# Decoder block on eight cores: the member indices of the expert stage computed on GpSimd instead of VectorE

## The chip, the cores and the metric

The kernel runs on the 8 cores of one Trainium2 chip. Each core does the same program on its own 512 of the 4096 rows (batch 4, half a sequence each), so there is no exchange between cores. The metric is the device time in microseconds (us) of the slowest core; a lower one is better.

## The reference, cut to what matters

The block adds three layers to x (4 x 1024 x 256) in turn: self-attention with relative positions, cross-attention, and a layer of product-key experts. The change lies in the third:

```python
def _L0_ffn_ref(x, norm_w, wq, keys, expert_down, expert_up):
    HEADS, DIM_KEY, K, NUM_KEYS = 8, 128, 16, 64
    x_norm = x * rsqrt(mean(x * x, -1) + EPS) * norm_w
    q = (x_norm @ wq).reshape(B, T, HEADS, 2, DIM_KEY)
    sim = einsum('bthpd,hkpd->pbthk', q, keys)
    s1, i1 = top_k(sim[0], K)              # 16 of 64 keys, per token and head
    s2, i2 = top_k(sim[1], K)
    all_idx    = i1[..., :, None] * NUM_KEYS + i2[..., None, :]
    all_scores = s1[..., :, None] + s2[..., None, :]
    final_scores, pk = top_k(all_scores, K)          # 16 of the 256 pairs
    final_idx = take_along_axis(all_idx, pk)
    hidden = gelu(einsum('btd,bthkd->bthk', x_norm, expert_down[final_idx]))
    return einsum('bthk,bthkd->btd', hidden * relu(final_scores), expert_up[final_idx])
```

## The kernel before, in words

A core's 512 rows are four tiles of 128 tokens, tokens on the partitions. Self-attention and cross-attention take about the first 419 us; then `experts` runs the expert stage, one block in which TensorE (PE), ScalarE (ACT), VectorE (DVE), GpSimd (POOL) and SyncE each run a list of instructions written out by hand, held together by semaphores. All 4096 experts are computed densely and weighted by a table that is zero but for the picked ones. For each tile t = 0 to 3:

- TensorE makes the key scores (`key_scores`, L1388); ScalarE copies them to `sim`, which lies in `g_ctx` (L1464, `copy_scores(t + 1)`, behind the first GELU of tile t). There is one `sim`, one `top` and one `topi` for all tiles.
- VectorE picks the best 16 of 64 keys for each of 16 groups (8 heads x 2 sides). `best_keys` finds the first eight (MAX8, L609); `positions_of_best` finds where they stand and blanks them (FIND_INDEX8 L616, MATCH_REPLACE8 L617, one pair for each group); `next_keys` (L624) and `positions_of_next` (L630) do the same for the next eight. L1531 then copies the positions to `f_topf`.
- `pair_sums` and `best_sums` (L642 to L651) sum the candidate pairs, 80 for each head instead of 256, in `cand`; `ranks_of_pairs` finds the 16 best and their positions in the list of 80 (L669, L670, L673, L676), and then turns each position c into the ranks of its two members with ten instructions on 128 x 128 elements (L680 to L689): row rank a = max(c/8 - 1, 0) + e, column rank b = c - 8 (c/8) - e + (8 where c/8 is 1), e = max(c - 72, 0). They are all VectorE's; five of them wait for an earlier one's semaphore. The result is `f_ab`, in bf16, reordered from by-head to by-rank.
- `look_up(t)` (L1539, L1543) compares the ranks with 0 to 15 and multiplies by `topf`, and L1544 writes the scores; with this `pick_ready` rises. TensorE sums and transposes (`pick_transposes`, L1410, L1411), ScalarE copies (L1471 to L1473), and `one_hots(t)` waits for these copies. The storage of the eight 128-wide columns of `f_cf` is also that of `eq[0]`, the first output of `look_up`.
- `one_hots(t)` (L1557 to L1571) makes the one-hot tables `f_colw` and `f_rowhot`. TensorE multiplies them to the weights (`weights(t)`, L1424), ScalarE copies these to `f_wd` (L1488), and GpSimd multiplies in the GELU values, eight instructions on 128 x 512 elements for each of the tiles 0 to 2 (`product(t)`, L1618); for tile 3 VectorE does both at once (L1581). TensorE's `result(t)` (L1438) gives the output. ScalarE's first GELU of tile t + 1 (L1480) waits for the whole product of tile t.

The order on VectorE for tile t is: `total(t - 2)`, `positions(t)` with the rest of the groups, `pair_sums`, `best_sums`, `ranks_of_pairs`, `look_up(t)`, then of the next tile `first_keys(t + 1)` (a wait for `sim_copied`, then L609) and `positions_of_best` of the first `EARLY` = 10 groups, and `one_hots(t)`. For tile 0 what comes before `ranks_of_pairs` is done in the cross-attention stage. TensorE's order for tile t is `hidden(t, 0..7)` (L1398), with `pick_transposes(t)` behind the last group (behind the fourth in tile 0), `key_scores(t + 2)`, `result(t - 1)`, `weights(t)`.

`then(ins)` is VectorE waiting for its own instruction's semaphore. `carry=True` adds a one-element memset.

Of the kernel before, what the change touches and what calls it, by code (L numbers as in the profile page):

```python
# [7 lines left out]
ALU = mybir.AluOpType  # L8
# [5 lines left out]
U32 = mybir.dt.uint32  # L14
# [11 lines left out]
QTILES = NQ // P  # L26
HALF = 512
FH, NK = 8, 64
GS = 2 * FH
LOW = -3e38  # L30
FK = 16

NP0, NP1, NP2 = FK, 7 * 8, 8
# [572 lines left out]
def best_keys(nc, top, sim):  # L606

    for g in range(GS):
        last = nc.vector.max(top[:, g, 0:8], sim[:, g, :])  # L609
    return last  # L610


def positions_of_best(nc, top, topi, sim, groups=range(GS)):

    for g in groups:
        nc.vector.max_index(topi[:, g, 0:8], top[:, g, 0:8], sim[:, g, :])  # L616
        last = nc.vector.match_replace(sim[:, g, :], top[:, g, 0:8], sim[:, g, :], LOW)  # L617
    return last


def next_keys(nc, top, sim):

    for g in range(GS):
        last = nc.vector.max(top[:, g, 8:16], sim[:, g, :])  # L624
    return last
# [8 lines left out]
def pair_sums(nc, top, cand):  # L634

    def wide(v, n):

        return v.unsqueeze(3).to_broadcast([P, v.shape[1], v.shape[2], n])

    pairs = top.rearrange("p (h s) k -> p h s k", s=2)  # L640
    s1, s2 = pairs[:, :, 0, :], pairs[:, :, 1, :]
    nc.vector.tensor_tensor(cand[:, :, 0:NP0], s1[:, :, 0:1].to_broadcast([P, FH, FK]), s2, ALU.add)  # L642
    nc.vector.tensor_tensor(cand[:, :, NP0:NP0 + NP1].rearrange("p h (a b) -> p h a b", b=8), wide(s1[:, :, 1:8], 8),
                            s2[:, :, 0:8].unsqueeze(2).to_broadcast([P, FH, 7, 8]), ALU.add)
    return nc.vector.tensor_tensor(cand[:, :, NP0 + NP1:NP], s1[:, :, 8:16], s2[:, :, 0:1].to_broadcast([P, FH, 8]), ALU.add)


def best_sums(nc, cand, val):

    for h in range(FH):  # L650
        last = nc.vector.max(val[:, h, 0:8], cand[:, h, :])  # L651
    return last


def ranks_of_pairs(nc, then, cand, val, cf, ab):

    TT, TS, STT = nc.vector.tensor_tensor, nc.vector.tensor_scalar, nc.vector.scalar_tensor_tensor
    ci, cg = cf[:, 6, :].bitcast(U32), cf[:, 7, :].bitcast(U32)

    def by_rank(v):  # L660

        return v.rearrange("p (k h) -> p h k", h=FH)

    def by_head(v):
        return v.rearrange("p (h k) -> p h k", k=FK)

    civ = by_head(ci)
    for h in range(FH):
        nc.vector.max_index(civ[:, h, 0:8], val[:, h, 0:8], cand[:, h, :])  # L669
        last = nc.vector.match_replace(cand[:, h, :], val[:, h, 0:8], cand[:, h, :], LOW)  # L670
    then(last, carry=True)
    for h in range(FH):
        last = nc.vector.max(val[:, h, 8:16], cand[:, h, :])  # L673
    then(last, carry=True)
    for h in range(FH):
        last = nc.vector.max_index(civ[:, h, 8:16], val[:, h, 8:16], cand[:, h, :])  # L676
    then(last)

    c_f, g_f, e_f, g1, lo, g8, be = (cf[:, n, :] for n in range(7))
    nc.vector.tensor_copy(c_f, ci)  # L680
    then(TS(cg, ci, 3, None, ALU.logical_shift_right))
    then(nc.vector.tensor_copy(g_f, cg))
    TS(e_f, c_f, -float(NP0 + NP1), 0.0, ALU.add, ALU.max)
    TS(g1, g_f, -1.0, 0.0, ALU.add, ALU.max)
    TS(g8, g_f, 1.0, 8.0, ALU.is_equal, ALU.mult)
    then(STT(out=lo, in0=g_f, scalar=-8.0, in1=c_f, op0=ALU.mult, op1=ALU.add))
    TT(by_rank(ab[:, 0, :]), by_head(g1), by_head(e_f), ALU.add)
    then(TT(be, lo, e_f, ALU.subtract))
    then(TT(by_rank(ab[:, 1, :]), by_head(be), by_head(g8), ALU.add))  # L689


def cross_attention(nc, a, consts, ident, w, mask8, x1, ctx_all, xrT, km, sim, top, topi, cand, val, prefetch):
# [604 lines left out]
def experts(nc, ident, iota, steps2, x2, xrT, out, km, dn, up, tables_in, room, sim, top, topi, cand, val):  # L1297
# [5 lines left out]
    with ExitStack() as ctx:  # L1303
        def sb(name, shape, dt=F32):
            return ctx.enter_context(nc.sbuf_tensor(name, shape, dt))

        def sem(name):
            return ctx.enter_context(nc.semaphore(name))
# [7 lines left out]
        cf = sb("f_cf", [P, 8, FH * K])  # L1316
        ab = sb("f_ab", [P, 2, FH * K], BF16)
# [36 lines left out]
        w_ready = sem("f_w_ready")  # L1354
        w_copied = sem("f_w_copied")
        gw_ready = sem("f_gw_ready")
        y_ready = sem("f_y_ready")
        y_done = sem("f_y_done")


        NH, NW = NC // 4, P // 16
        EARLY = 10
        WPARTS = 3
        TH = 4

# [7 lines left out]
        @block.sync  # L1373
        def _(sp):
            for t in range(QTILES):
                sp.wait_ge(y_done, t + 1)
                sp.dma_start(out[t * P:(t + 1) * P, :], y[:, :]).then_inc(y_out, 16)
            sp.wait_ge(y_out, QTILES * 16)
# [124 lines left out]
        def _(dve):  # L1503
            TT, TS, STT = nc.vector.tensor_tensor, nc.vector.tensor_scalar, nc.vector.scalar_tensor_tensor
# [6 lines left out]
            def then(ins, carry=False):  # L1511

                steps[0] += 1
                ins.then_inc(chain, 1)
                dve.wait_ge(chain, steps[0])
                if carry:
                    nc.vector.memset(spare[:, :], 0.0)

            def first_keys(t):
                dve.wait_ge(sim_copied, t * 2)  # L1520
                nc.vector.memset(spare[:, :], 0.0)
                then(best_keys(nc, top, sim), carry=True)

            def positions(t):

                if t > 0:
                    then(positions_of_best(nc, top, topi, sim, range(EARLY, GS)), carry=True)
                    then(next_keys(nc, top, sim), carry=True)
                    positions_of_next(nc, top, topi, sim).then_inc(sim_used, 1)
                    dve.wait_ge(sim_used, t)  # L1530
                nc.vector.tensor_copy(topf[:, :, :, :].rearrange("p s k h -> p h s k"), topi.rearrange("p (h s) k -> p h s k", s=2))  # L1531

            def look_up(t):

                if t > 0:

                    dve.wait_ge(pickT_copied, 2 * t)
                for side in range(2):
                    last = TT(eq[side], ab[:, side:side + 1, :].to_broadcast([P, K, FH * K]), iota[:, 0:K, :], ALU.is_equal)  # L1539
                then(last)  # L1540
                for side in range(2):
                    eqr = eq[side].rearrange("p j (k h) -> p j k h", h=FH)
                    TT(eqr, eqr, topf[:, side, :, :].unsqueeze(2).to_broadcast([P, K, K, FH]), ALU.mult)  # L1543
                TS(by_rank(score[:, :]), val[:, :, :], 0.0, None, ALU.max).then_inc(pick_ready, 1)  # L1544
# [39 lines left out]
            def total(t):  # L1584
                if t > 0:

                    dve.wait_ge(y_out, t * 16)
                dve.wait_ge(y_ready, t + 1)
                TT(y[:, :], ps_y[:, 0:D], x2[:, t, :], ALU.add).then_inc(y_done, 1)
# [3 lines left out]
            for t in range(QTILES):  # L1593
                if t >= 2:
                    total(t - 2)
                positions(t)
                if t > 0:

                    then(pair_sums(nc, top, cand), carry=True)
                    then(best_sums(nc, cand, val), carry=True)  # L1600
                ranks_of_pairs(nc, then, cand, val, cf, ab)
                look_up(t)
                if t + 1 < QTILES:
                    first_keys(t + 1)
                    positions_of_best(nc, top, topi, sim, range(EARLY))
                one_hots(t)
            total(QTILES - 2)
            product(QTILES - 1)
# [2 lines left out]
        @block.gpsimd  # L1611
        def _(pool):
            def product(t):
                pool.wait_ge(gel_done, t * NH + NH)
                for g in range(NW):
                    pool.wait_ge(w_copied, t * NW + g + 1)
                    toks = slice(g * P // NW, (g + 1) * P // NW)
                    nc.gpsimd.tensor_tensor(wd[:, :, toks], gel[:, :, toks], wd[:, :, toks], ALU.mult).then_inc(gw_ready, 1)  # L1618

            for t in range(QTILES):  # L1620
                if t > 0:
                    product(t - 1)

def build(nc, a, out):
# [4 lines left out]
    with ExitStack() as held:  # L1632
# [90 lines left out]
        def load_experts(sp):  # L1723
            loads = ((iotas[:, :], a["f_iota"]), (dn[:, :, :], chunks(a["f_dnT"])), (up[:, :, :], a["f_up"]))
            assert len(loads) == TABLES
            for dst, src in loads:
                sp.dma_start(dst, src).then_inc(tables_in, 16)

        cross_attention(nc, a, consts, ident, w, mask8, x1, ctx_all, xrT, km, sim, top[:, :, :], topi[:, :, :],
                        cand, val, load_experts)  # L1730
        experts(nc, ident, iota, steps2, x1, xrT, out, km, dn, up, tables_in, room[:, :], sim, top[:, :, :], topi[:, :, :],
                cand, val)

# [72 lines left out]
```

## Time and profile before

| | us |
|---|---|
| time, median of 3 runs (646.58 to 662.46) | 647.29 |
| the profiled execution's own time | 646.85 |
| its span on the slowest core, core 7 (first to last instruction) | 645.1 |
| spans of the eight cores | 639.3 to 645.1 |
| the expert stage in that span | 419.1 to 645.1 |
| busy in the whole span: PE, DVE, ACT, POOL | 535.5, 509.5, 300.2, 154.3 |

The profile is of one execution. Its span leaves out what lies before the first and behind the last instruction; that is 646.85 - 645.1 = 1.75 us here. The times in the rows below count from the start of the span of core 7. Each row of a timeline gives its start, its length, engine, line, operation, output and inputs by name, shapes and a count; brackets hold the idle time before it and what ended it.

### The profile page before, as it was taken

What the parts mean: (1) busy time and instruction counts of PE and PEld (TensorE: products, weight loads), DVE (VectorE), ACT (ScalarE), POOL (GpSimd) and SP (SyncE); (2) the same over time, 40 slices, a digit from 0 to 9 for tenths busy, and PEclk for the clock granted to TensorE, in tenths of its full rate; (3) what the DMA queues carried; (4) which work ended last, traced back from release to release, by engine and by line L of the source; (5) the groups of instructions that cost most, each with busy time, mean ns of one, the idle gap of its engine ahead of it and who ended that gap; (6) DMA issues with size and microseconds to landing.
All of it is one profiled execution on the core that took longest, in us unless ns stands there. A gap on an engine that the chain in (4) does not pass through costs nothing. (4 is left out here: it accounts for less than half of the span.)

```text
span 645.1 us, 11599 instructions; the slowest of 8 cores (639.3 to 645.1 us)
## 1 busy us (share of the span) xinstructions
PE 535.5 (83%) x4310; PEld 450.3 (70%) x4310; DVE 509.5 (79%) x1631; ACT 300.2 (47%) x533; POOL 154.3 (24%) x156
## 2 busy tenths in 40 slices
PE   1680589999999999999867999587878996986968
PEld 0350468888788878888645987365876995886867
DVE  3650488888888988898667756899999999996970
ACT  1130487888788788888624342221530340241000
POOL 2331334333333333333025000000710330250000
PEclk9995699999999999999998878589888997997979
DMA  7252111221211211100049500000000000000000
GB/s 174 84 196 86 47 48 47 67 85 67 67 40 38 72 39 41 39 27 13 1 136 355 230 1 2 0 2 1 4 1 2 11 3 1 3 10 1 1 11 8
DMA packets 17864, 33.22 MB, mean 51 GB/s; under 512 B 3472, under 2 KB 11408, under 8 KB 17424
## 3 DMA queue, kind: packets, MB, share of 16 engines
q1 hardware_dynamic: 17808, 32.48, 15.3%
q8 instruction: 34, 0.56, 0.4%
q14 instruction: 22, 0.18, 0.1%
HBM read 27.24 MB, written 5.24 MB: 50 GB/s over the span
## 5 line engine op out<-in xcount | busy, mean ns | idle before, releaser
L412 PE MATMUL b_ps_s<-g_trig_r,b_uv 128*128 128x512 f32 x384 | 113.7, 405 | 6.4 <-DMA g_ks<-k_s 6.4
L533 DVE CUSTOM_DVE_ANT_0 b_sx<-b_ps_s,b_odd 128x512 f32<-128x512 f32 x128 | 83.2, 687 | 36.1 <-ACT b_odd L476 27.1
L493 ACT CAST b_pT<-b_ps_t 128x512 fp32r<-128x512 f32 x128 | 68.9, 591 | 31.4 <-PE b_ps_t L423 31.1
L566 DVE TENSOR_TENSOR b_pT<-b_ps_t,b_pT 128x512 fp32r<-128x512 f32 x128 | 81.8, 680 | 1.7 <-ACT b_pT L493 1.7
L1618 POOL TENSOR_TENSOR f_wd<-g_room,f_wd 128x512 f32<-128x512 f32 x24 | 38.5, 1644 | 179.0 <-ACT f_wd L1488 179.0
L412 PEld LDWEIGHTS b_ps_s<-g_trig_r,b_uv 128*128 128x128 f32 x384 | 68.3, 191 | 17.9 <-DMA g_ks<-k_s 6.7
L484 ACT ACTIVATE b_probs<-b_sx,b_nmax 128x1024 f32<-128x1024 f32 x64 | 73.9, 1155 | 12.6 <-DVE b_nmax L537 12.2
L435 PE MATMUL b_ps_o<-b_pT,g_vr 128*128 128x512 f32 x256 | 71.1, 403 | 1.9 <-DVE b_pT L566 1.6
L423 PE MATMUL b_ps_t<-g_ident,b_probs 128*128 128x128 f32 x512 | 66.7, 273 | 4.1 <-ACT b_probs L484 4.1
L423 PEld LDWEIGHTS b_ps_t<-g_ident,b_probs 128*128 128x128 f32 x512 | 59.1, 140 | 14.9 <-ACT b_probs L484 7.5
L1398 PE MATMUL f_ps_h<-g_xrT,g_dn 128*128 128x128 f32 x512 | 60.7, 281 | 6.0 <-ACT g_room L1480 6.0
L1398 PEld LDWEIGHTS f_ps_h<-g_xrT,g_dn 128*128 128x128 f32 x512 | 59.5, 196 | 7.1 <-ACT g_room L1480 6.6
L1438 PE MATMUL f_ps_y<-g_up,f_wd 128*128 128x256 f32 x256 | 58.7, 392 | 1.4 <-DVE f_wd L1581 1.4
L435 PEld LDWEIGHTS b_ps_o<-b_pT,g_vr 128*128 128x128 f32 x256 | 48.2, 192 | 15.9 <-DVE b_pT L566 5.6
L1438 PEld LDWEIGHTS f_ps_y<-g_up,f_wd 128*128 128x128 f32 x256 | 50.4, 198 | 9.1 <-issue 1.9
L598 POOL TENSOR_TENSOR b_uv<-b_uvf,b_uv 128x512 fp32r<-128x512 f32 x32 | 41.1, 1283 | 58.1 <-DVE b_r L547 29.2
L1424 PE MATMUL f_ps_w<-f_colw,f_rowhot 128*128 128x32 bf16 x1536 | 41.5, 178 | 12.9 <-DVE f_rowhot L1571 6.0
L1424 PEld LDWEIGHTS f_ps_w<-f_colw,f_rowhot 128*128 128x128 bf16 x1536 | 40.4, 98 | 15.3 <-issue 14.5
L413 PE MATMUL b_ps_s<-g_ks,g_qu 128*128 128x512 f32 x128 | 50.5, 395 | 0.0
L590 POOL TENSOR_TENSOR b_uvf<-b_r 128x256 f32<-128x256 f32 x32 | 23.6, 737 | 107.8 <-DVE b_r L547 107.8
L1488 ACT COPY f_wd<-f_ps_w 128x512 f32<-128x512 f32 x24 | 26.5, 1103 | 48.6 <-PE f_ps_w L1424 47.7
L1480 ACT ACTIVATE g_room<-f_ps_h 128x512 f32<-128x512 f32 x32 | 19.1, 600 | 49.3 <-PE f_ps_h L1398 37.6
(219 smaller groups left out, 872.2 us busy)
## 6 DMA issues: line engine op xcount, KB each, us to landing
g_ks<-k_s SPq DMA_DIRECT2D x16, 256.0 KB
g_dn<-in_f_dnT_dram SPq DMA_DIRECT2D x1, 4096.0 KB, 23.4
g_up<-in_f_up_dram SPq DMA_DIRECT2D x1, 4096.0 KB, 32.8
k_s<-a_parts SPq DMA_DIRECT2D x8, 256.0 KB
g_qv<-qv_s SPq DMA_DIRECT2D x32, 64.0 KB
g_qu<-qu_s SPq DMA_DIRECT2D x32, 64.0 KB
d_pT<-in_f_wqT_dram SPq DMA_DIRECT2D x1, 2048.0 KB, 10.8
a_x<-in_x_dram SPq DMA_DIRECT2D x4, 256.0 KB, 6.0
```

Of the source, the lines that this page charges most:

```text
L412: nc.tensor.matmul(ps_s[:, s % 2, w, :], uv[:, u, pu, w, q], trig_r[:, pt, w, :], start=(n == 0), stop=False)
L413: nc.tensor.matmul(ps_s[:, s % 2, w, :], qu[:, u, q], ks[:, u, w * PAIRS:(w + 1) * PAIRS], start=False, stop=True).then_inc(ready, 1)
L423: mm = nc.tensor.transpose(ps_t[:, g, j * P:(j + 1) * P], probs[:, s % 2, (4 * g + j) * P:(4 * g + j + 1) * P], ident[:, :])
L435: mm = nc.tensor.matmul(ps_o[:, :], vr[:, j, h // HG * HG:(h // HG + 1) * HG, :, :].rearrange("p h n d -> p (h n d)"), pT[:, h % 2, part, ...
L484: nc.scalar.activation(probs[:, s % 2, :], sx[:, s % 2, :], ACT.Exp, bias=nmax[:, s % 2:s % 2 + 1], scale=SCALE, accum_out=rsum[:, h // HG ...
L493: nc.scalar.copy(pT[:, h % 2, 0, 4 * g:4 * g + 4, i * P:(i + 1) * P], ps_t[:, g, :].rearrange("p (j n) -> p j n", j=4)).then_inc(hi_done, 1)
L533: nc.vector.tensor_tensor_reduce(out=sx[:, s % 2, n * PAIRS:(n + 1) * PAIRS], in0=ps_s[:, s % 2, 0, :], in1=odd[:, s % 2, :], scale=1.0, s ...
L566: nc.vector.tensor_tensor(pT[:, h % 2, 1, at[0], at[1]], ps_t[:, g, :].rearrange("p (j n) -> p j n", j=4), pT[:, h % 2, 0, at[0], at[1]].b ...
L598: nc.gpsimd.tensor_tensor(uv[:, h % 2, 1, :, cols], uvf[:, n, :, :], uv[:, h % 2, 0, :, cols].bitcast(F32), ALU.subtract).then_inc(uv_low, 1)
L1398: mm = nc.tensor.matmul(ps_h[:, g % 2, j * P:(j + 1) * P], dn[:, k, (4 * g + j) * P:(4 * g + j + 1) * P], xrT[:, k, t * P:(t + 1) * P], st ...
L1424: mm = nc.tensor.matmul(ps_w[:, g % 2, j * NC:(j + 1) * NC], rowhot[:, tok // PAIR, :, tok % PAIR], colw[:, n, tok // PAIR, :, tok % PAIR] ...
L1438: mm = nc.tensor.matmul(ps_y[:, 0:D], wd[:, c, :], up[:, c, :], start=(c == 0), stop=(c == NC - 1))
```

## The change

The ten arithmetic instructions behind `ranks_of_pairs` are taken from VectorE, but for the shift of the position by three bits (before L681), which stays. The others become ten on GpSimd, in a new function `members_of_pairs`: two copies (integer to float), four `tensor_scalar` and four `tensor_tensor`, where the fused multiply-add of L686 is split in two. GpSimd waits for its own semaphore at three places (`after`). A semaphore `ranks_ready` starts it, and `ab_ready` tells VectorE that `f_ab` is there. GpSimd does this for tile t behind `product(t - 1)`.

VectorE does `first_keys(t + 1)` and the first `BEHIND_RANKS` = 3 groups of `positions_of_best` between the ranks and `look_up(t)`; behind `look_up(t)` it does groups 3 to 13 (`EARLY` rises from 10 to 14), so that two and not six groups are left for `positions(t + 1)`. In tile 3 there is no next tile, and nothing lies between the ranks and the wait.

```diff
-def ranks_of_pairs(nc, then, cand, val, cf, ab):
+def ranks_of_pairs(nc, then, cand, val, cf):
...
-    c_f, g_f, e_f, g1, lo, g8, be = (cf[:, n, :] for n in range(7))
-    nc.vector.tensor_copy(c_f, ci)
-    then(TS(cg, ci, 3, None, ALU.logical_shift_right))
-    then(nc.vector.tensor_copy(g_f, cg))
-    TS(e_f, c_f, -float(NP0 + NP1), 0.0, ALU.add, ALU.max)
+    return TS(cg, ci, 3, None, ALU.logical_shift_right)
+
+
+def members_of_pairs(nc, after, cf, ab):
+
+    TT, TS, copy = nc.gpsimd.tensor_tensor, nc.gpsimd.tensor_scalar, nc.gpsimd.tensor_copy
+    ci, cg = cf[:, 6, :].bitcast(U32), cf[:, 7, :].bitcast(U32)
+    c_f, g_f, e_f, g1, lo, g8 = (cf[:, n, :] for n in range(6))
...
+    copy(g_f, cg)
+    after(copy(c_f, ci))
+    TS(lo, g_f, -8.0, None, ALU.mult)
     TS(g1, g_f, -1.0, 0.0, ALU.add, ALU.max)
     TS(g8, g_f, 1.0, 8.0, ALU.is_equal, ALU.mult)
-    then(STT(out=lo, in0=g_f, scalar=-8.0, in1=c_f, op0=ALU.mult, op1=ALU.add))
+    after(TS(e_f, c_f, -float(NP0 + NP1), 0.0, ALU.add, ALU.max))
     TT(by_rank(ab[:, 0, :]), by_head(g1), by_head(e_f), ALU.add)
-    then(TT(be, lo, e_f, ALU.subtract))
-    then(TT(by_rank(ab[:, 1, :]), by_head(be), by_head(g8), ALU.add))
+    TT(c_f, c_f, lo, ALU.add)
+    after(TT(g8, g8, e_f, ALU.subtract))
+    return TT(by_rank(ab[:, 1, :]), by_head(c_f), by_head(g8), ALU.add)
...
-        EARLY = 10
+        BEHIND_RANKS, EARLY = 3, 14
...
-                ranks_of_pairs(nc, then, cand, val, cf, ab)
+                ranks_of_pairs(nc, then, cand, val, cf).then_inc(ranks_ready, 1)
+                if t + 1 < QTILES:
+                    first_keys(t + 1)
+                    positions_of_best(nc, top, topi, sim, range(BEHIND_RANKS))
+                dve.wait_ge(ab_ready, t + 1)
                 look_up(t)
                 if t + 1 < QTILES:
-                    first_keys(t + 1)
-                    positions_of_best(nc, top, topi, sim, range(EARLY))
+                    positions_of_best(nc, top, topi, sim, range(BEHIND_RANKS, EARLY))
                 one_hots(t)
...
             for t in range(QTILES):
                 if t > 0:
                     product(t - 1)
+                pool.wait_ge(ranks_ready, t + 1)
+                members_of_pairs(nc, after, cf, ab).then_inc(ab_ready, 1)
```

## Rows read from the trace of the kernel before

**Rows 1.** Windows: busy time of each engine, one window per tile of the expert stage

```profile
core 7: us, PE busy (x) PEld busy (x) DVE busy (x) ACT busy (x) POOL busy (x), PEclk, DMA share, GB/s
419.09:471.00 51.91, 40.22 (x600) 34.46 (x601) 51.08 (x228) 16.91 (x25) 13.42 (x8) 0.89 0.01 2
471.00:523.30 52.30, 47.24 (x619) 42.43 (x619) 51.58 (x235) 15.05 (x22) 11.50 (x8) 0.94 0.01 4
523.30:575.50 52.20, 42.30 (x611) 39.73 (x610) 51.49 (x236) 14.79 (x21) 13.58 (x8) 0.93 0.01 4
575.50:645.10 69.60, 54.90 (x636) 49.77 (x634) 44.96 (x106) 4.29 (x9) 0.00 (x0) 0.87 0.02 5
```

**Rows 2.** Waits in the expert stage: us in total, times, longest

```profile
PE f_ps_x L1410 <- DVE f_score L1544: 18.0, 4, 5.7
DVE f_y L1589 <- PE f_ps_y L1438: 16.0, 1, 16.0
DVE f_hi L1557 <- ACT f_wpart L1473: 4.6, 1, 4.6
```

**Rows 3.** Timeline of tile 1, VectorE's ten instructions and what follows

```profile
478.67 0.23 DVE L680 CAST f_cf<-f_cf 128x128 f32<-128x128 uint32 x1
478.81 0.22 DVE L681 TENSOR_SCALAR f_cf<-f_cf 128x128 uint32<-128x128 uint32 x1
...
480.06 0.73 DVE L687 TENSOR_TENSOR f_ab<-f_cf 128x128 bf16<-128x128 f32 x1
480.41 0.50 DVE L688 TENSOR_TENSOR f_cf<-f_cf 128x128 f32<-128x128 f32 x1
...
481.71 1.23 DVE L1539 TENSOR_TENSOR f_cf<-f_ab,g_iota 128x2048 bf16<-128x2048 bf16 x1
```

**Rows 4.** Windows of VectorE in tile 1: L680 to L689, first keys, ten groups of positions

```profile
core 7: us, DVE busy (x), PEclk, DMA share, GB/s
478.67:481.71 3.04, 2.87 (x10) 1.00 0.00 0
486.53:488.65 2.12, 2.12 (x18) 0.78 0.04 8
488.69:492.60 3.91, 3.91 (x42) 0.69 0.00 0
```

**Rows 5.** Timelines of GpSimd: two adds, a memset and the one behind it

```profile
107.42 0.74 POOL L590 TENSOR_TENSOR b_uvf<-b_r 128x256 f32<-128x256 f32 x1 [5.99 <-DVE b_r L547]
108.12 0.72 POOL L592 TENSOR_TENSOR b_uvf<-b_r 128x256 f32<-128x256 f32 x1
...
1.64 0.52 POOL L228 MEMSET g_wp<- 64x512 f32 x1
2.10 0.95 POOL L228 MEMSET g_qu<- 64x1024 f32 x1
```

**Rows 6.** Groups by line: count, busy us, mean ns of one

```profile
L598 POOL TENSOR_TENSOR b_uv<-b_uvf,b_uv 128x512 fp32r<-128x512 f32 x32 | 41.1, 1283 | 58.1 <-DVE b_r L547 29.2 <-ACT b_uv L499 28.9
```

**Rows 7.** Timeline: hand-over from ScalarE to GpSimd in tile 0

```profile
454.69 1.12 ACT L1488 COPY f_wd<-f_ps_w 128x512 f32<-128x512 f32 x1 [10.26 <-PE f_ps_w L1424]
455.95 2.68 POOL L1618 TENSOR_TENSOR f_wd<-g_room,f_wd 128x512 f32<-128x512 f32 x1 [99.56 <-ACT f_wd L1488]
```

**Rows 8.** Timeline of tile 0: the scores of tile 1 arrive, and VectorE around them

```profile
426.53 0.23 DVE L680 CAST f_cf<-f_cf 128x128 f32<-128x128 uint32 x1
427.20 1.07 ACT L1464 COPY g_ctx<-f_ps_s 128x512 f32<-128x512 f32 x2
429.57 1.22 DVE L1539 TENSOR_TENSOR f_cf<-f_ab,g_iota 128x2048 bf16<-128x2048 bf16 x1
```

**Rows 9.** Timeline: from the scores to ScalarE's last copy, tiles 1 and 2

```profile
486.38 0.28 DVE L1544 TENSOR_SCALAR f_score<-g_val 128x128 f32<-128x128 f32 x1
486.71 1.07 PE L1410 MATMUL f_ps_x<-f_identb,f_cf 128*128 128x128 bf16 x16 [4.04 <-DVE f_score L1544]
490.10 0.29 ACT L1473 CAST f_wpart<-f_ps_x 128x128 bf16<-128x128 f32 x1
...
538.74 0.28 DVE L1544 TENSOR_SCALAR f_score<-g_val 128x128 f32<-128x128 f32 x1
543.14 0.29 ACT L1473 CAST f_wpart<-f_ps_x 128x128 bf16<-128x128 f32 x1
```

**Rows 10.** Timeline: VectorE while GpSimd is busy, tile 1, and without it

```profile
461.92 7.45 POOL L1618 TENSOR_TENSOR f_wd<-g_room,f_wd 128x512 f32<-128x512 f32 x6
463.30 1.98 DVE L624 MAX8 g_top<-g_ctx 128x8 f32<-128x64 f32 x15
468.57 1.41 DVE L1531 CAST f_topf<-g_topi 128x256 bf16<-128x256 uint32 x1
...
419.47 0.74 DVE L1531 CAST f_topf<-g_topi 128x256 bf16<-128x256 uint32 x1 [0.16 <-issue]
```

More of the change, by code:

```diff
@@ L652, in best_sums @@
     return last
-def ranks_of_pairs(nc, then, cand, val, cf, ab):
-    TT, TS, STT = nc.vector.tensor_tensor, nc.vector.tensor_scalar, nc.vector.scalar_tensor_tensor
+def ranks_of_pairs(nc, then, cand, val, cf):
+    TS = nc.vector.tensor_scalar
     ci, cg = cf[:, 6, :].bitcast(U32), cf[:, 7, :].bitcast(U32)
-    def by_rank(v):
-        return v.rearrange("p (k h) -> p h k", h=FH)
     def by_head(v):
@@ L677, in ranks_of_pairs, with by_rank, by_head @@
     then(last)
-    c_f, g_f, e_f, g1, lo, g8, be = (cf[:, n, :] for n in range(7))
-    nc.vector.tensor_copy(c_f, ci)
-    then(TS(cg, ci, 3, None, ALU.logical_shift_right))
-    then(nc.vector.tensor_copy(g_f, cg))
-    TS(e_f, c_f, -float(NP0 + NP1), 0.0, ALU.add, ALU.max)
+    return TS(cg, ci, 3, None, ALU.logical_shift_right)
[3 more added lines that the diff above has]
+    c_f, g_f, e_f, g1, lo, g8 = (cf[:, n, :] for n in range(6))
+    def by_rank(v):
+        return v.rearrange("p (k h) -> p h k", h=FH)
+    def by_head(v):
+        return v.rearrange("p (h k) -> p h k", k=FK)
+    copy(g_f, cg)
+    after(copy(c_f, ci))
+    TS(lo, g_f, -8.0, None, ALU.mult)
     TS(g1, g_f, -1.0, 0.0, ALU.add, ALU.max)
     TS(g8, g_f, 1.0, 8.0, ALU.is_equal, ALU.mult)
-    then(STT(out=lo, in0=g_f, scalar=-8.0, in1=c_f, op0=ALU.mult, op1=ALU.add))
+    after(TS(e_f, c_f, -float(NP0 + NP1), 0.0, ALU.add, ALU.max))
     TT(by_rank(ab[:, 0, :]), by_head(g1), by_head(e_f), ALU.add)
-    then(TT(be, lo, e_f, ALU.subtract))
-    then(TT(by_rank(ab[:, 1, :]), by_head(be), by_head(g8), ALU.add))
+    TT(c_f, c_f, lo, ALU.add)
+    after(TT(g8, g8, e_f, ALU.subtract))
+    return TT(by_rank(ab[:, 1, :]), by_head(c_f), by_head(g8), ALU.add)
 def cross_attention(nc, a, consts, ident, w, mask8, x1, ctx_all, xrT, km, sim, top, topi, cand, val, prefetch):
@@ L1356, in experts @@
         gw_ready = sem("f_gw_ready")
+        ranks_ready = sem("f_ranks_ready")
+        ab_ready = sem("f_ab_ready")
+        pool_steps = sem("f_pool_steps")
         y_ready = sem("f_y_ready")
@@ L1618, in product, with after @@
                     nc.gpsimd.tensor_tensor(wd[:, :, toks], gel[:, :, toks], wd[:, :, toks], ALU.mult).then_inc(gw_ready, 1)
+            done = [0]
+            def after(ins):
+                done[0] += 1
+                ins.then_inc(pool_steps, 1)
+                pool.wait_ge(pool_steps, done[0])
             for t in range(QTILES):
```

## The prediction

> **What bounds the kernel now.** I read the busy time per tile first. VectorE is busy for 51.08 of 51.91 us in tile 0, and for 51.58 of 52.30 and 51.49 of 52.20 in the next two [rows 1]; TensorE has 5 to 12 us of room in each. The waits say the same from the other side: TensorE waits four times, 18.0 us in all, for VectorE's `f_score`, and VectorE's own long waits in the stage are two, both in or behind tile 3 (4.6 us for ScalarE's copy of the picks, 16.0 us for the last matmuls) [rows 2]. So in tiles 0 to 2 each us that VectorE neither works nor waits is a us of the whole. In tile 3 the chain runs from VectorE's ranks through the look-up, TensorE's pick transposes, ScalarE's copies and VectorE's one-hots to the last matmuls, with nothing beside it: a delay of `f_ab` there is a delay of the end.
>
> **What leaves VectorE.** The ten instructions take 3.04 us from L680 to the start of L1539 in tile 1 [rows 3, 4]. One stays, the shift. It starts at what was 478.67, takes 0.22 and lets the next instruction start 0.14 behind it, as L681 does behind L680 [rows 3].
>
> **The cover.** The first keys take 2.12 us; ten groups of positions take 3.91, so one takes 0.391 and three take 1.17 [rows 4]. With 0.05 for the waits between, VectorE has 3.34 us to do beside GpSimd in tiles 0 to 2, and nothing in tile 3. This work is moved, not added; so are the four further groups, which leave `positions` of the next tile.
>
> **GpSimd's chain, L.** The trace shows no copy, no `tensor_scalar` and nothing 128 columns wide on GpSimd. Nearest is the add: at 256 columns the next one starts 0.70 us behind it [rows 5], at 512 columns one takes 1.28 [rows 6]. The line through both is 0.12 us plus 2.27 ns a column, so 0.41 at 128 columns; I use 0.42. For one-input instructions the ends are the memset (0.46 us for 512 columns, so 0.12 for 128) [rows 5], which reads nothing, and the add, 0.42, or 0.70 should a fused pair of operations or an integer conversion cost as much as twice the columns. I take 0.30, a little nearer to the add, which like them reads SBUF. For the strided bf16 write VectorE shows 0.73 against 0.50 for the plain one [rows 3], so I add 0.2 to each of the two adds that write `f_ab`. Three waits for its own semaphore: an instruction ends 0.04 to 0.06 after its successor could start [rows 5], and the hand-over from ScalarE to GpSimd took 455.95 - 455.81 = 0.14 [rows 7]; 0.15 each. L = 4 x 0.42 + 2 x 0.2 + 6 x 0.30 + 3 x 0.15 = 4.33 us. Ends: 6 x 0.12 + 1.68 + 0.45 = 2.85 at the low one; all ten at 0.42 gives 5.05; all ten at 0.70 gives 7.85.
>
> The Trainium skill (GPSIMD Engine Reference, Engine selection) calls one-input elementwise work on GpSimd roughly line-rate and two-input work about two times slower than on VectorE, and advises VectorE for elementwise work. As an estimate from that page, one-input instructions near the memset's rate would bring L to about 3.3 us and the kernel to about 641.
>
> **Tiles 1 and 2.** The shift ends 0.22 behind the old start of L680, GpSimd starts 0.14 later [rows 7], runs L, and the hand-over back costs 0.05. L1539 starts at L + 0.41 where it was at 3.04: a shift of L - 2.63. It has 3.34 us of moved work in front of it, so the saving is 3.34 - (L - 2.63) = 5.97 - L, at most 2.87 when GpSimd is done first. With 4.33 it is 1.64 a tile, 3.28 for both; VectorE waits some 1.2 us for `ab_ready`.
>
> **Tile 0.** The scores of tile 1 are in `sim` only at 427.20 + 1.07 = 428.27 [rows 8], but VectorE will want them at 426.53 + 0.14 = 426.67. It waits 1.6 us, with a cover of 3.34 behind it: L1539 at 431.66 against 429.57 before, 2.09 later with 3.34 moved in front, so 1.25 saved. GpSimd would let it start at 426.94 + L = 431.27, so for any L under 4.7 the scores decide.
>
> **Tile 3.** No cover: L - 2.63 = 1.70 us lost, in full.
>
> **The picks.** Before, 6.03 us of work stood between the look-up and `one_hots`; now it is eleven groups, 4.30, starting 0.14 behind the start of L1544, so 4.44. ScalarE's last copy ends 4.01 us behind that start in tile 1 (490.39 - 486.38) and 4.69 in tile 2 (543.43 - 538.74) [rows 9]: nothing, and 0.3 with the hand-over. Tile 3 waited before and waits as long.
>
> **TensorE and the clock.** Before tile 1's `pick_transposes` TensorE idles 4.04 us [rows 9]. That gap hardly changes: `one_hots` of tile 0 ends 1.57 (four groups) - 1.25 = 0.32 later and carries `hidden` with it, and the look-up of tile 1 comes -1.25 + 1.70 = 0.45 later. So I count no change of the granted clock. GpSimd's queue: `product(t - 1)` stands ahead of the new work and ends at 461.92 + 7.45 = 469.37 [rows 10], the ranks are ready at 478.9; nine us of room. No DMA is moved.
>
> **Sum.** 1.25 + 3.28 - 1.70 - 0.30 = 2.5 us saved, on 646.85 us of the profiled execution: 644.3. The median of 647.29 lies 0.44 above that execution, so against it the gain is 3.0 us; I keep 644.3. In terms of L the saving is 1.25 + 2 (5.97 - L) - (L - 2.63) - 0.3 = 15.52 - 3 L up to L = 4.7, and 20.24 - 4 L above. It crosses zero at L = 5.06.
>
> **Rivals.**
>
> A, GpSimd too slow. A `tensor_scalar` with two operations, or an integer conversion, costs more than an add, and the wait for `ab_ready` takes the place of what was removed, bare in tile 3. It decides from L = 5.06, barely above the ten adds' 5.05 at one price. With 0.51 on average for ten, between the adds of 128 and of 256 columns, and the 0.4 and 0.45 as above, L is 5.95: 20.24 - 23.8 = -3.6, so 650.4 us, slower. At 7.85 it is 658.0, 1.7% above. For it: only adds are shown, and four of the six one-input instructions do more than a copy. Against it: the memset's 0.12 shows that the fixed cost of an instruction is small.
>
> B, the shared path. Beside GpSimd's product, VectorE's cast L1531 took 1.41 us, against 0.74 in tile 0 without it, and it ended only once GpSimd had; the fifteen MAX8 beside the same product took 1.98 [rows 10], 0.13 each, no longer than 2.12 for sixteen with GpSimd idle [rows 4]. If the first keys and positions were held up like the cast, nothing would be covered, and all four tiles would lose 1.70: 6.8 us and the 0.3, 654.0. The MAX8 row speaks against it. The Trainium skill (SBUF — State Buffer, Who interferes with whom) has VectorE and GpSimd share a pair of ports as an exclusive lock, taken by VectorE's two-port modes and by its instructions with two SBUF inputs, not by those with one input outside these modes; the row on MAX8 and the row on the cast agree.
>
> C, the gain is hidden. If TensorE, or GpSimd's product with ScalarE's GELU behind it, sets the period of the tiles, the 4.5 us of tiles 0 to 2 are lost and tile 3's 1.70 stays: 648.6. TensorE's 4 us idle before each pick speaks against it [rows 2].
>
> D, GpSimd is quick: L of 3.3 or less, one-input instructions near the memset. Then tiles 1 and 2 save 2.67 to 2.87 each, tile 3 loses 0.2 to 0.7: 640.4 to 641.5.
>
> **How the numbers follow.** Chances: the forecast (L between 3.4 and 5.06) 0.50, D 0.14, A 0.27 (0.20 of it below 651.5), C 0.05, B 0.04. The likeliest is 644.3. The range runs from 640.4 (L at its low end) to 651.5 (L = 6.2), which leaves out the rest of A, B and some scatter of the runs. Its own range is 641.5 to 647. Two per cent is 12.9 us, about what a measurement of this kernel can tell from no change: faster by more than that has 0.01, since even with L at nothing the cover's caps allow 1.25 + 5.74 + 2.6, slower by more needs L above 8.3 and has 0.03, within 2% has 0.96.
>
> **What would show it.** Ten GpSimd instructions a tile over 3.9 to 4.9 us; `look_up` waiting about 1.2 us for GpSimd in tiles 1 and 2 and about 4.3 in tile 3; the first MAX8 for tile 1 waiting 1.6 us for ScalarE in tile 0; tile periods of about 50.7 us for tiles 1 and 2 against 52.3; MAX8 and FIND_INDEX8 beside GpSimd no longer than before. It is wrong if the chain takes over 5.1 us, if VectorE's searches grow beside it, or if `one_hots` waits over 0.5 us for the picks in tiles 0 to 2.

## The result, and the profile after

The changed kernel is slower: 655.0 us (median of 11 runs) against 648.03, ratio 1.0125 with a 95% interval of 1.0083 to 1.0167, so about 8 us. The ratios here and below leave out the executions in which the cores of a die ran at a lower granted clock and some per cent longer, so they are not those of the medians. Forecast were 2.5 us less. The profiled execution took 654.86 us, with a span of 653.1 on core 6; before it was 646.85 and 645.1. Below, the changed kernel's line numbers are 14 higher in `experts` (L1553 for L1539), and 17 higher for GpSimd's product (L1635 for L1618).

GpSimd's chain in tile 1, from the timeline:

```profile
480.45 0.23 DVE L675 TENSOR_SCALAR f_cf<-f_cf 128x128 uint32<-128x128 uint32 x1
480.74 0.29 POOL L691 CAST f_cf<-f_cf 128x128 f32<-128x128 uint32 x1 [9.59 <-DVE f_cf L675]
480.98 0.29 POOL L692 CAST f_cf<-f_cf 128x128 f32<-128x128 uint32 x1
481.36 0.54 POOL L693 TENSOR_SCALAR f_cf<-f_cf 128x128 f32<-128x128 f32 x1
481.96 0.65 POOL L694 TENSOR_SCALAR f_cf<-f_cf 128x128 f32<-128x128 f32 x1
482.67 0.66 POOL L695 TENSOR_SCALAR f_cf<-f_cf 128x128 f32<-128x128 f32 x1
483.40 0.65 POOL L696 TENSOR_SCALAR f_cf<-f_cf 128x128 f32<-128x128 f32 x1
484.13 0.77 POOL L697 TENSOR_TENSOR f_ab<-f_cf 128x128 bf16<-128x128 f32 x1
484.54 0.46 POOL L698 TENSOR_TENSOR f_cf<-f_cf 128x128 f32<-128x128 f32 x1
484.95 0.46 POOL L699 TENSOR_TENSOR f_cf<-f_cf 128x128 f32<-128x128 f32 x1
485.49 0.76 POOL L700 TENSOR_TENSOR f_ab<-f_cf 128x128 bf16<-128x128 f32 x1
486.29 1.23 DVE L1553 TENSOR_TENSOR f_cf<-f_ab,g_iota 128x2048 bf16<-128x2048 bf16 x1 [2.27 <-POOL f_ab L700]
```

L, from GpSimd's first start to its last end, is 486.25 - 480.74 = 5.51 us, not 4.33. The adds follow each other 0.41 apart, as the line through [rows 5, 6] gave, and the copies 0.24; the misses are the `tensor_scalar`, 0.60 apart with one operation and 0.72 with two. L1553 starts 5.84 us behind the shift, against 3.04 [rows 3]: 2.80 later in each tile.

Windows by tile, columns as in [rows 1]:

```profile
419.70:472.72 53.02, 43.44 (x599) 37.06 (x600) 50.13 (x218) 16.86 (x25) 18.63 (x18) 0.83 0.01 2
472.72:528.84 56.12, 49.20 (x594) 43.47 (x593) 51.71 (x227) 13.45 (x19) 14.80 (x18) 0.77 0.01 4
528.84:582.86 54.02, 50.57 (x623) 47.06 (x622) 50.75 (x227) 15.37 (x22) 16.95 (x19) 0.77 0.01 4
582.86:653.10 70.24, 56.41 (x651) 52.02 (x649) 42.26 (x97) 5.24 (x11) 5.08 (x10) 0.87 0.02 5
```

All four are longer than before, tiles 1 and 2 by 3.8 and 1.8 us, and VectorE is busy in these two for 51.7 and 50.8 us, against 51.6 and 51.5, although instructions were taken from it. Its timeline behind `one_hots` shows with what. These are the cast and the first pair sum of tile 1, then the cast and the three pair sums of tile 2:

```profile
468.78 2.97 DVE L1545 CAST f_topf<-g_topi 128x256 bf16<-128x256 uint32 x1
471.37 0.49 DVE L642 TENSOR_TENSOR g_cand<-g_top 128x128 f32<-128x128 f32 x1
...
522.96 1.67 DVE L1545 CAST f_topf<-g_topi 128x256 bf16<-128x256 uint32 x1
524.24 1.53 DVE L642 TENSOR_TENSOR g_cand<-g_top 128x128 f32<-128x128 f32 x1
525.69 1.73 DVE L643 TENSOR_TENSOR g_cand<-g_top 128x448 f32<-128x448 f32 x1
527.35 1.29 DVE L645 TENSOR_TENSOR g_cand<-g_top 128x64 f32<-128x64 f32 x1
```

and GpSimd's product beside them in tile 2:

```profile
520.06 6.89 POOL L1635 TENSOR_TENSOR f_wd<-g_room,f_wd 128x512 f32<-128x512 f32 x5
527.20 2.60 POOL L1635 TENSOR_TENSOR f_wd<-g_room,f_wd 128x512 f32<-128x512 f32 x2 [0.26 <-ACT f_wd L1502]
```

From the cast's start to the end of the last pair sum it took 3.75, 5.68 and 4.84 us in tiles 1 to 3, against 2.17, 3.17 and 1.90 before: 7.0 us more. Without the product the four instructions take 1.5 to 1.7 us (in the runs with a short product below), so some 2.5 us of this hold were there before. It is the hold of [rows 10], grown. The waits of the stage:

```profile
PE f_ps_x L1424 <- DVE f_score L1558: 19.3, 4, 6.4
DVE f_y L1603 <- PE f_ps_y L1452: 15.5, 2, 14.3
DVE f_cf L1553 <- POOL f_ab L700: 10.7, 4, 5.6
DVE f_hi L1571 <- ACT f_wpart L1487: 5.3, 3, 4.5
```

The ledger between the two profiled spans, one execution each, every term a difference of times counted from the start of the stage, in us:

| | forecast | measured |
|---|---|---|
| look-up 2.80 later in four tiles, less 3.34 moved ahead of it in three | -2.8 | +1.2 |
| waits for the picks, tiles 1 and 2 (0.42, 0.44) | +0.3 | +0.9 |
| cast and pair sums held by GpSimd's product | 0 | +7.0 |
| VectorE waits for TensorE's result of tile 0 | 0 | +1.2 |
| rowhot of tile 2 no longer beside the product (10.00 to 8.89) | 0 | -1.1 |
| last matmuls, 15.74 to 14.05 | 0 | -1.7 |
| earlier stages | 0 | +0.6 |
| sum | -2.5 | +8.1 (spans: +8.0) |

Why the product moved into VectorE's way. Four more groups stand ahead of `one_hots` (1.57 us), so weights and product start later, and four fewer behind it, so VectorE is at the cast sooner. In tile 1 that alone is the 1.56 us by which the cast grew. From tile 2 on a second thing adds to it: TensorE's queue holds `result(t - 1)` between the pick transposes and `weights(t)`. Counted from the stage's start, tile 1's look-up is 3.97 us later, tile 1's product 7.95 (99.09 against 91.14), VectorE's arrival at the cast only 2.42.

The other half of the 7.95 is TensorE's clock. From the first pick transpose to `weights(1)` it took 20.82 us before (486.71 to 507.53) and 24.81 after (491.29 to 516.10), 3.99 more. Two parts of that, the transposes and `result(0)`, then the last matmuls of the kernel, before and after:

```profile
core 7: us, PE busy (x), PEclk, DMA share, GB/s
486.71:489.43 2.72, 2.72 (x33) 0.69 0.03 6
493.72:507.53 13.81, 13.81 (x65) 1.00 0.00 0
626.66:642.41 15.75, 15.74 (x64) 0.89 0.00 1
...
core 6: us, PE busy (x), PEclk, DMA share, GB/s
491.29:494.89 3.60, 3.60 (x34) 0.50 0.02 5
499.30:516.10 16.80, 16.80 (x66) 0.81 0.00 0
636.37:650.43 14.06, 14.05 (x64) 1.00 0.00 0
```

So the last matmuls' gain of 1.7 is the clock too, 1.00 against 0.89. What the clock costs in all is taken up below.

### The profile page after: what moved, and what is told of

Same layout as the page of the kernel before. It is cut to its first block and busy times, and to the rows that moved or that the text cites. A ratio compares the mean times of both kernels' runs of the same rounds, so it can differ in the third digit from the quotient of the medians.

```text
span 653.1 us, 11605 instructions; the slowest of 8 cores (650.5 to 653.1 us)
## 1 busy us (share of the span) xinstructions
PE 551.6 (84%) x4310; PEld 463.8 (71%) x4310; DVE 505.5 (77%) x1595; ACT 299.9 (46%) x533; POOL 171.4 (26%) x196
## 5 line engine op out<-in xcount | busy, mean ns | idle before, releaser
L484 ACT ACTIVATE b_probs<-b_sx,b_nmax 128x1024 f32<-128x1024 f32 x64 | 73.9, 1154 | 12.4 <-DVE b_nmax L537 12.0
L1412 PE MATMUL f_ps_h<-g_xrT,g_dn 128*128 128x128 f32 x512 | 67.5, 302 | 2.0 <-ACT g_room L1494 2.0
L1412 PEld LDWEIGHTS f_ps_h<-g_xrT,g_dn 128*128 128x128 f32 x512 | 66.6, 217 | 2.7 <-ACT g_room L1494 2.2
L1452 PE MATMUL f_ps_y<-g_up,f_wd 128*128 128x256 f32 x256 | 63.4, 415 | 1.4 <-DVE f_wd L1595 1.4
L1452 PEld LDWEIGHTS f_ps_y<-g_up,f_wd 128*128 128x128 f32 x256 | 53.8, 211 | 10.6 <-issue 2.0
L1635 POOL TENSOR_TENSOR f_wd<-g_room,f_wd 128x512 f32<-128x512 f32 x24 | 35.1, 1502 | 86.8 <-ACT f_wd L1502 86.7
L1494 ACT ACTIVATE g_room<-f_ps_h 128x512 f32<-128x512 f32 x32 | 19.1, 598 | 52.2 <-PE f_ps_h L1412 44.1
## 6 DMA issues: line engine op xcount, KB each, us to landing
d_pT<-in_f_wqT_dram SPq DMA_DIRECT2D x1, 2048.0 KB, 10.2
```

The source lines that it names most:

```text
L484: nc.scalar.activation(probs[:, s % 2, :], sx[:, s % 2, :], ACT.Exp, bias=nmax[:, s % 2:s % 2 + 1], scale=SCALE, accum_out=rsum[:, h // HG ...
L1412: mm = nc.tensor.matmul(ps_h[:, g % 2, j * P:(j + 1) * P], dn[:, k, (4 * g + j) * P:(4 * g + j + 1) * P], xrT[:, k, t * P:(t + 1) * P], st ...
L1452: mm = nc.tensor.matmul(ps_y[:, 0:D], wd[:, c, :], up[:, c, :], start=(c == 0), stop=(c == NC - 1))
```

## The experiments

"P" in the expectations is the product's hold, "T" TensorE's queue, "M" the prediction's view that moved groups cost nothing, "C" TensorE's clock, "L" the length of GpSimd's chain. Ratios are to the kernel before.

**Four groups alone.** On the kernel before:

```diff
-        EARLY = 10
+        EARLY = 14
```

> The kernel before with EARLY = 14 instead of 10: only the four further groups of positions (1.57 us) move ahead of one_hots; all arithmetic stays on VectorE. Theory P (VectorE's cast L1531 and its pair sums can't run beside GpSimd's product, so behind one_hots VectorE is held until the product ends, and what delays one_hots delays the product): each of tiles 1 to 3 ends 1.57 us later, 4.7 us in all, ratio about 1.007 to the kernel before, and the cast's mean length grows by about 1.5 us. Rival M (the groups are moved, not added, as the prediction had it): ratio 1.000. Rival C (the loss is all in TensorE's granted clock): 1.000 too, unless the mean clock falls from 0.918.

Measured: 1.0065 (1.0040 to 1.0090), about 4 us. Cast and product in tile 1, from its timeline:

```profile
462.63 7.47 POOL L1618 TENSOR_TENSOR f_wd<-g_room,f_wd 128x512 f32<-128x512 f32 x6
466.44 4.25 DVE L1531 CAST f_topf<-g_topi 128x256 bf16<-128x256 uint32 x1
```

The cast is issued 3.66 us before GpSimd is done at 470.10 and ends 0.59 us behind it; the groups of VectorE's instructions by line have its mean at 3214 ns, against 1419 before. No instruction was added or changed, and half of the loss is here. P holds, M falls. The cast of tile 1 grew by 2.84 us, more than the 1.57 of the groups: GpSimd's first instruction of the product, issued while VectorE still wrote `f_rowhot`, now took 4.91 us against about 1.25 for the later ones, so the hold also goes the other way.

**The order alone, and the engine alone.** The changed order with all arithmetic on VectorE (twice), and GpSimd's chain in the old order:

```diff
-                look_up(t)
                 if t + 1 < QTILES:
                     first_keys(t + 1)
-                    positions_of_best(nc, top, topi, sim, range(EARLY))
+                    positions_of_best(nc, top, topi, sim, range(BEHIND_RANKS))
+                look_up(t)
+                if t + 1 < QTILES:
+                    positions_of_best(nc, top, topi, sim, range(BEHIND_RANKS, EARLY))
```

> The order of the changed kernel (first keys and three groups ahead of look_up, EARLY = 14) with the ten instructions still on VectorE: what is left of the change is GpSimd's chain. Theory P with T (the look-up comes 3.3 us later for TensorE, whose result and weights are queued behind the pick transposes, so weights, product and the next tile's cast come later too): 5 to 8 us slower, ratio 1.008 to 1.012, most of the whole loss. Rival L (the length of GpSimd's chain is the loss): about 1.000, with the loss only where GpSimd computes. Rival C: slower only if the mean clock is near 0.88 as in the changed kernel.

> The order of the changed kernel with the ten instructions on VectorE, once more, since the first time one execution alone was undisturbed. Theory P with T: 4 to 5 us slower than the kernel before, ratio 1.006 to 1.009, at a mean clock of 0.91; the rest of the changed kernel's loss then belongs to GpSimd's chain (1.2 us bare), the picks and the fallen clock.

> The other half of the two-by-two: the ten instructions on GpSimd, but the order of the kernel before (nothing between the ranks and the look-up, first keys and ten groups behind it, EARLY = 10). GpSimd's chain lies bare in all four tiles. From its measured length each look-up comes 2.8 us later (5.84 - 3.04) and nothing is moved: theory: 4 x 2.8 = 11.2 us slower, less what VectorE would have waited for GpSimd's product; ratio 1.014 to 1.018. If the costs of order and of engine simply added up to the changed kernel's loss, it would have to be 3 to 5 us, ratio about 1.006.

The order alone: 1.0103 (1.0089 to 1.0118); the first time gave no ratio, its shortest execution took 650.99 us. The engine alone: 1.0192 (1.0178 to 1.0206). Its waits on VectorE:

```profile
DVE f_cf L1553 <- POOL f_ab L700: 22.5, 4, 5.6
```

So GpSimd's chain lies bare in each of the four tiles, 5.6 us each, and 12.4 us are lost where four times 2.80 are 11.2. Its casts and pair sums take what they took before (2.20, 3.21 and 1.92 us). Order 6.7 and engine 12.4 make 19.1 apart and 8.1 together: the cover is worth 11.0, near three times 3.34 = 10.0. It does what it was for, but to have it costs most of what it saves. The order alone has some 2.5 us more than the four groups alone. In its trace VectorE waits for the picks of tiles 0 to 2, 0.42 to 0.43 us each, 1.3 in all, and in the run with the groups alone it does not; the rest is not isolated, so what T adds by itself is not shown.

**Fewer groups, the rest as changed.**

```diff
-        BEHIND_RANKS, EARLY = 3, 14
+        BEHIND_RANKS, EARLY = 3, 10
```

> The changed kernel with EARLY = 10: seven groups (2.7 us) behind the look-up, six left for the next tile. Theory P: one_hots comes as soon as the picks are copied, 0 to 0.2 us earlier than now, and the 1.57 us of work put behind it run while VectorE would wait for GpSimd's product anyway: about as long as the changed kernel, ratio 1.010 to 1.013. Rival M (each wait of VectorE is added to the time): the wait for the picks grows by 1.5 us a tile and nothing comes back, 4.5 us more, ratio 1.019.

1.0136 (1.0099 to 1.0174), like the changed kernel. VectorE waits for the picks 10.2 us in all instead of 5.3, and casts and pair sums of tiles 1 to 3 take 7.3 instead of 14.3, what they took before the change: one wait stands for the other.

**Tile 3 back on VectorE.**

```diff
-                dve.wait_ge(ab_ready, t + 1)
+                if t + 1 < QTILES:
+                    dve.wait_ge(ab_ready, t + 1)
```

(with the ten instructions of before for the last tile, and none on GpSimd)

> The changed kernel with tile 3's ten instructions back on VectorE, where nothing covers GpSimd's chain. Measured there: L1553 starts 5.84 us behind the shift's start against 3.04 before. All theories that give GpSimd's chain its length in tile 3: 2.8 us less than the changed kernel, ratio about 1.008. If the tail were bound by something else (TensorE's result of tile 2, which runs beside), less.

1.0068 (1.0039 to 1.0097): 3.7 us less than the changed kernel; the two intervals also allow the expected 2.8.

**The product taken away,** before and after; all but 2 of each 16 tokens keep their weights without the GELU factor:

```diff
-                    toks = slice(g * P // NW, (g + 1) * P // NW)
+                    toks = slice(g * P // NW, g * P // NW + 2)
```

> The kernel before with GpSimd's product cut to 2 of each 16 tokens (64 instead of 512 columns an instruction), so that most GELU factors are left out: nothing is left that could hold VectorE's cast and pair sums, and the GELU of the next tile starts at once. It is the base for the next run. Theory P: the casts of tiles 1 to 3 fall from 1.41, 2.40 and 1.13 us to 0.74, so about 2.7 us less than the kernel before, and 1.1 more where rowhot of tile 2 ran beside the product: ratio 0.994 to 0.997. Rival M: 1.000.

> The changed kernel with the same cut of GpSimd's product. Theory P: with nothing to hold the cast and the pair sums, the changed kernel differs from the kernel before with the same cut by GpSimd's chain alone (three times 2.8 - 3.34, and 2.8 bare in tile 3: 1.2 us), the waits for the picks (0.9) and for TensorE's result (0 to 1.3): 2 to 3.5 us, against 8.0 in the full kernels; ratio to the kernel before 0.998 to 1.001. Rival C (TensorE's clock makes the loss): the difference stays near 8 us, ratio 1.006 or more, with a mean clock near 0.88.

0.9928 (0.9892 to 0.9964) and 0.9953 (0.9926 to 0.9980). The change costs 0.0025 or 1.6 us here, close to the 1.2 of the chain; the two intervals allow up to about 4.5, but not 8. All casts are back at their unheld length:

```profile
L1531 DVE CAST f_topf<-g_topi 128x256 bf16<-128x256 uint32 x4 | 3.0, 754 | 0.3 <-issue 0.2
```

(before, short product: 3.0 us in all, 754 ns on average). Both ratios lie a little under what was expected; the sign and the difference are P's.

**A short chain** on GpSimd: two copies and two subtractions that write zeros, so the member indices are left out.

> The changed kernel with GpSimd's chain cut to four instructions: the two copies and two subtractions that write zeros to f_ab, in place of the ten; the member indices are left out. The rest, with the order and EARLY = 14, is the changed kernel's. The chain shrinks from 5.5 us to about 2.0. Theory P with T: the waits of 0.55, 2.27 and 2.29 us for GpSimd in tiles 0 to 2 go and the look-ups, TensorE's result and weights, and the product come that much earlier; tile 3 saves 3.5: about 8 us less than the changed kernel, ratio 0.998 to 1.003, the same as before with the ten instructions nearly gone. Rival M would have the kernel at 5.5 to 6.5 us under the kernel before, ratio 0.991, since a quick chain was forecast to save that.

0.9972 (0.9913 to 1.0030): a little under the 0.998 to 1.003 of P and T, and M's 0.991 is just outside the interval, so this run alone would not decide. Casts and pair sums take 14.1 us in its trace, nearly the 14.3 of the changed kernel: even with the arithmetic nearly free, the order takes back most or all of the gain.

**TensorE's clock.** The changed kernel's granted clock is 0.77 to 0.83 in tiles 0 to 2, where before it was 0.89 to 0.94 [rows 1]; its mean is 0.88 against 0.92, between TensorE's two levels, 1.2 and 2.4 GHz. Before the pick transposes of tiles 0 and 1 TensorE had idled 5.3 and 6.4 us, against 2.6 and 4.0 before the change. Fillers ahead of the wait for the scores were to keep TensorE busy:

```diff
+                for j in range(FILL[t]):
+                    nc.tensor.matmul(ps_x[:, 3 * P:4 * P], dn[:, 0, 0:P], xrT[:, 0, 0:P], start=(j == 0), stop=(j == FILL[t] - 1))
                 pe.wait_ge(pick_ready, t + 1)
```

> The kernel before with filler matmuls on TensorE (16, 28, 40, 40 of 128 columns in float32, about 0.11 us each, into 128 free columns of ps_x) ahead of its wait for the scores, so that TensorE idles little before each pick. It adds no result. Theory P: TensorE is not the bound there, so only the pick transposes and what follows get faster where the clock had fallen (0.76 in the first 7 us behind tile 1's wait): 0 to 2 us less, mean clock above 0.918. Rival C: the clock is worth more, 3 us or over. If the fillers cost clock later on, slower.

> The changed kernel with filler matmuls on TensorE (40, 44, 24, 32) ahead of its waits for the scores of 5.3, 6.4, 3.0 and 4.6 us. Rival C (the idle of 5.3 us in tile 0 lowers the granted clock to 0.81 for the rest, and this is most of the 8 us): mean clock back to 0.915 or above and 4 us or more gained, ratio 1.006 or less. Theory P: at most 2 us, since VectorE's holds and GpSimd's chain stay, ratio 1.009 to 1.013.

> The changed kernel with fewer fillers (18, 20, 12, 14) ahead of TensorE's waits for the scores. The fillers of e6 took 0.23 to 0.27 us each, not 0.11, and ran past the scores by 5 us in tile 0, so that run did not test the clock. At 0.23 to 0.27 us these take 4.1 to 5.4 us of waits of 5.3 and 6.4, and 2.8 to 3.8 of 3.0 and 4.6. Rival C (the lowered clock, 0.88 against 0.92, is a part of the loss of its own): mean clock above 0.90 and 2 us or more gained on the changed kernel, ratio 1.009 or less. Theory P, T and L alone: clock up or not, ratio 1.011 to 1.014.

The first two, 1.0101 (1.0037 to 1.0165) and 1.0200 (1.0143 to 1.0258), missed what they were made for: a filler is two instructions in the trace and took 0.23 us, not 0.11, and in tile 0 the pick transposes began 2.1 and 6.9 us behind the scores. The first still says one thing, on its core 1 with a span of 647.8 us: with the clock at 0.97 and 1.00 in the windows where it was 0.93 and 0.94, VectorE's look-ups of tiles 1 and 2 on the kernel before start within 0.1 us of where they did. The third gave 1.0097 (1.0069 to 1.0125), between what was expected with and without a share of the clock: cores at 0.89 and at 0.92, and 1.8 us gained, which both intervals allow to be nothing. That the order alone (0.91) loses 6.7 us and the engine alone (0.90 to 0.91) 12.4 shows that a loss of this size needs no low clock. On the changed kernel's own runs, cores at 0.90 and above had spans of 648.6 us on average and those at 0.87 to 0.89 of 650.9.

The run with tile 3 back on VectorE says more, as its tiles 0 to 2 are the changed kernel's. In its profiled execution the clock between the look-ups of tiles 0 to 3 was 0.90, 0.93 and 0.87, against 0.82, 0.77 and 0.77. The look-up of tile 3 starts 171.39 us behind the start of the stage there and 176.73 in the changed kernel, of which 2.80 are the bare chain of tile 3. The other 2.5 us came with the clock: the casts and pair sums take 11.7 us there and 14.3 in the changed kernel, and the wait of 1.2 us for `f_y` is absent. Its last matmuls, at 0.89, take 15.74 us instead of 14.05 and give 1.7 back. An estimate from these two executions is therefore that the low clock cost the changed kernel 2.5 us in tiles 0 to 2 and some 0.8 net, and that 4.4 of the 7.0 us of the hold stand without it. What lowered the clock stays open: TensorE idled 5.4 and 8.5 us before the transposes of tiles 0 and 1 in the one with the higher clock too.

**Fewer groups on the kernel before,** as P suggests: `EARLY` = 8, twice, and 6.

> The kernel before with EARLY = 8 instead of 10: two groups (0.78 us) move from ahead of one_hots to behind it. Theory P: the weights and the product come 0.78 us earlier, and VectorE reaches the cast after the product: the holds of 0.67, 1.66 and 0.39 us shrink by what they have up to 0.78: 1.5 to 2 us less, ratio 0.997 to 0.998. Rival M: 1.000.

> The kernel before with EARLY = 8 once more, as the best version found: theory P: 1.5 to 3.5 us less, ratio 0.994 to 0.998; rival M: 1.000.

> The kernel before with EARLY = 6: the cover behind the look-up is 2.12 + 2.35 + 0.14 = 4.6 us against 4.0 and 4.7 from the scores to ScalarE's last copy, so the picks are hardly waited for. Theory P: 0.67 + 1.66 + 0.39 = 2.7 us less at most, ratio 0.996 to 0.998. Rival M: 1.000. If a wait for the picks shows, slower than EARLY = 8.

With 8: 0.9942 (0.9894 to 0.9990), then 0.9988 (0.9967 to 1.0009); with 6: 0.9975 (0.9925 to 1.0025). With 8 the casts are no longer held in the trace of the repeat (four in 3.0 us), and 1.1 us are left of the hold, on the pair sums of tile 2; but the time gained, 1 to 4 us, is not settled. No complete version tried is shown to beat the kernel before by more than that.

## Why the prediction was wrong

**What bounds the kernel** held: tiles 0 to 2 by VectorE, tile 3 by the bare chain. VectorE's busy time, however, contains waits: a held instruction is busy in these views. The 1.41 us of the cast in [rows 10], against 0.74, was in part such a wait, and the prediction read 99% busy as 99% work.

**GpSimd's chain** was mis-sized: 4.33 forecast, 5.51 measured, beyond the sum's break-even of 5.06; the estimate of 3.3 was further off. The term is the one-input instructions, 0.30 each, where `tensor_scalar` took 0.60 to 0.72; the memset was the wrong neighbour. With 5.51 the prediction's own formula gives 20.24 - 22.0 = -1.8, a kernel 1.8 us slower, 648.7: rival A, in sign. This alone would have stayed in the range.

**"This work is moved, not added"** is the step that failed: it put at nothing what the runs show as 7.0 of the 8 us (4.4 where the clock did not fall). Moving four groups across `one_hots` changes nothing in VectorE's sum and everything in when GpSimd's product runs against the cast and the pair sums; four groups alone cost 0.65%, and with the product cut short the whole change costs 1.6 us. The row for it was in hand, and so was the rule: the Trainium skill (SBUF — State Buffer, Who interferes with whom) names casts, which can run in a two-port mode, and instructions with two inputs in SBUF as those that can contend with GpSimd. The runs agree with it: the searches beside GpSimd's chain kept their length (fifteen MAX8 in 1.98 us), and cast and sums did not. The prediction applied it to what was moved beside the new work and not to what the old work would now meet.

**TensorE's idle before the picks "hardly changes"** missed too: 6.4 us in tile 1, the longest in the waits above, against 4.04, since the look-up came 3.97 us later and not 0.45. What hangs on it, `result` and `weights`, was not followed in TensorE's queue at all. That the granted clock would not change missed too: 0.77 for 0.94 in tile 1 made the product 4.0 us later still. The 1.2 us for `f_y` came of both: the order alone, with its look-up of tile 1 later still (68.03 against 66.59 us behind the start of the stage) and `result(0)` at a clock of 1.00, has no such wait.

**Tile 0** was half right: VectorE waits 1.68 us for the scores of tile 1, forecast 1.6, but then 0.55 more for GpSimd, so 0.54 us were saved and not 1.25. **The picks** were mis-sized: 0.9 for 0.3, as tile 1's path from the scores to ScalarE's copy grew from 4.01 to 4.89 us; the 0.88 are the transposes at the lower clock, 3.60 us for 2.72. **Rival B** as it was worded, the searches held, is refuted; its mechanism, VectorE held by GpSimd, is what cost the time, at other instructions. **C** and **D** did not occur: TensorE still waits for the scores in every tile, and GpSimd's chain was long.

## What to carry to other kernels

When work is moved in an engine's list, draw up anew which instructions of it will run beside the other engine on a shared path: the sum of the list does not show it, and a held instruction counts as busy. Compare an instruction's length across tiles; where it varies, as here from 0.74 to 1.41 us [rows 10], it may be waiting, and the cause must be in the forecast. Cover made by delaying a step has a price for every engine that waits for this step, to be followed through that engine's queue.

## What had not been expected of the hardware

On 128 x 128 float32, GpSimd's one-input `tensor_scalar` is slower than its two-input add: 0.60 us start to start with one operation and 0.72 with two, against 0.41; a conversion from uint32 takes 0.24. The adds with a strided bf16 write are recorded at 0.77 against 0.46, but the next one starts 0.41 behind either: here the stride cost time only where the end was waited for. Where GpSimd's instructions of 1.25 us follow each other without a gap, a VectorE cast issued in between was held over three of them (4.25 us for 0.74). Where each had to wait for ScalarE's copy (one ends at 523.89, and GpSimd's next starts at 523.98), VectorE's pair sums got in one at a time, each 1.0 to 1.1 us longer. Why the one case differs from the other is not shown.
